# Routed expert layer with a low-rank second layer on one core: GpSimd begins behind the routing, the first tokens come on two queues, small tiles read their table and drain their outputs in another order

## The edit

GpSimd waits for the table before its first load, and drains its pipe once its sums are done. ScalarE starts two of the four token loads of the first tile; its other reads of the table (`routed`, six values) move behind its first weights. In small tiles SyncE reads the table between the loads of the slices rather than ahead of all of them. The second layer of the tile behind begins one slice sooner, and its last output moves from behind slice 7 to slice 5.

```diff
@@ sync: tile
-                here, after = expert(t), expert(t + 1)
-                ahead = batches(t + 1, n, PAD)
-                if back is not None:
-                    back_b = batches(back, n, PAD)
+                here = expert(t)
                 for j in range(NJ):
                     raw_free(t, j)
...
                     load_plain(here if k < NJ else after, k % NJ)
+                    if j == 1:
+                        ahead = batches(t + 1, n, PAD)
+                    if j == 4:
+                        after = expert(t + 1)
+                    if j == 5 and back is not None:
+                        back_b = batches(back, n, PAD)
@@ sync: start
-            load_x(0, batches(0, G, PAD))
+            for i in range(2):
+                batch = sp.value_load(table[0:1, T_SLOT + i:T_SLOT + i + 1], min_val=0, max_val=PAD)
+                sp.dma_start(x_raw[:, 0, i, :], xt[batch]).then_inc(x_in, 16)
@@ gpsimd
+            pool.wait_ge(table_ok, 1)
             for e in range(E):
                 for j in range(NJ):
                     add_weights(e, j)
+            pool.drain()
@@ tensor: tile
-                    if back is not None and j == 2:
+                    if back is not None and j == 1:
                         lora_a(back, n)
-                    if back is not None and 3 <= j < 2 + DC:
-                        outputs(back, n, j - 3, False)
-                if back is not None:
-                    outputs(back, n, DC - 1, False)
+                    if back is not None and 2 <= j < 2 + DC:
+                        outputs(back, n, j - 2, False)
                 down(t, n, NJ - 1, back)
@@ scalar: start
-            plan = routed(act)
+            act.wait_ge(table_ok, 1)
+            for i in range(2, G):
+                batch = act.value_load(table[0:1, T_SLOT + i:T_SLOT + i + 1], min_val=0, max_val=PAD)
+                act.dma_start(x_raw[:, 0, i, :], xt[batch]).then_inc(x_in, 16)
...
             weights(0, 0, W_PLAIN, 0)
+            plan = routed(act)
             act.wait_ge(x_in, 16 * G)
@@ scalar: tile
-                    if back is not None and j == 3:
+                    if back is not None and j == 2:
                         split_a(back, n)
-                    if back is not None and 4 <= j < 3 + DC:
-                        drain_output(back, n, j - 4, o_ps)
+                    if back is not None and 3 <= j < 3 + DC:
+                        drain_output(back, n, j - 3, o_ps)
...
-                if back is not None:
-                    drain_output(back, n, DC - 1, o_ps)
```

## What the kernel has to compute

```python
# x (128, 128, 512), cond (128, 8), E = 8 experts, H = 1024, R = 16
expert = argmax(cond, -1)                        # one expert for each of 128 batches
up   = einsum('bsd,bhd->bsh', x, W_up[expert])   + b_up[expert][:, None]
gate = einsum('bsd,bhd->bsh', x, W_gate[expert]) + b_gate[expert][:, None]
x = x + einsum('bsh,bdh->bsd', silu(up) * gate, W_down[expert]) + b_down[expert][:, None]
out = einsum('btc,oc->bto', x, W_base) + b_base
h = einsum('btc,erc->bter', x, As)
x = x + out + 2.0 * einsum('bter,eor,be->bto', h, Bs, cond)
```

## Baseline

| | us |
|---|---|
| median of 3 runs (lowest, highest) | 2597.93 (2596.06, 2601.48) |
| profiled execution, its own time | 2599.54 |
| its span in the trace | 2597.7 |
| TensorE busy in the span | 2545.3 (98%) |
| VectorE, ScalarE, GpSimd busy | 1968.5, 1537.4, 416.0 |
| table written (VectorE L1152) | 16.53 to 16.84 |
| four stretched VectorE operations of the routing, L1124, L1128, L1136, L1140 | 0.62, 1.23, 1.08, 1.18 |
| first conversion of weights, of tokens (ScalarE) | starts 21.59, 26.43 |
| first product of the layer (TensorE) | starts 28.44 |
| TensorE busy in 2408 to 2421, 2421 to 2446 (first tile of two batches) | 11.55, 22.25 |
| TensorE busy in 2490 to 2533, 2533 to 2576 (later tiles of two) | 42.76, 42.77 |
| eighth block sum of the first expert landed; its load issued | 130; 148.05 |

### One profiled run, no edit

The page is one execution under the profiler, slowest core; times in us unless marked ns, Lnnn a source line. Parts: engine busy times, 40 slices in busy tenths (PEclk is TensorE's granted clock), DMA queues, the critical chain, the costliest instruction groups (busy, mean ns, idle before and its releaser), DMA issues.

```text
span 2597.7 us, 56259 instructions
## 1 busy us (share of the span) xinstructions
PE 2545.3 (98%) x17912; PEld 2395.8 (92%) x17912; DVE 1968.5 (76%) x3235; ACT 1537.4 (59%) x2892; POOL 416.0 (16%) x580
## 2 busy tenths in 40 slices
PE   5999999999999999999999999999999999999998
PEld 4899999999999999999999999999999989999997
DVE  6888888888888887888888888877888864544554
ACT  3566566666666666666666666666666654443554
POOL 3322322222222222222222200000000000000000
PEclk9999999999999999999999999999999999999999
DMA  6766676667676667677667666555555564433554
GB/s 212 264 230 234 232 252 242 228 235 238 228 258 236 228 231 241 234 243 254 220 232 248 233 211 210 173 194 203 188 207 207 177 209 127 123 123 120 157 174 137
DMA packets 273517, 545.11 MB, mean 210 GB/s; under 512 B 69169, under 2 KB 74417, under 8 KB 273329
## 3 DMA queue, kind: packets, MB, share of 16 engines
q1 hardware_dynamic: 251808, 476.98, 54.9%
q0 software_dynamic: 21504, 67.13, 7.2%
q10 hardware_dynamic: 144, 0.28, 0.0%
HBM read 472.95 MB, written 71.30 MB: 210 GB/s over the span
## 4 chain that ended last, share of the span: by engine, by line
PE 93%; DVE 3%; issue 2%; ACT 1%; DMA 1%; SPq 0%; DVEq 0%; ACTq 0%
PE y_ps L597 9%; PE y_ps L599 9%; PE y_ps L598 9%; PE up_ps L597 8%; PE up_ps L599 7%; PE up_ps L598 7%; PE gate_ps L597 6%; PE gate_ps L598 6%; PE gate_ps L599 6%; PE pair_ps L597 6%; PE pair_ps L599 6%; PE pair_ps L598 6%; PE o_ps L597 2%; PE o_ps L599 2%; PE o_ps L598 2%
## 5 line engine op out<-in xcount | busy, mean ns | idle before, releaser
L1164 DVE TENSOR_TENSOR w_lo<-w_raw,w_hi 128x1792 fp32r<-128x1792 f32 (+1 forms) x281 | 515.0, 1833 | 154.0 <-ACT w_hi L837 150.1
L837 ACT ACTIVATE w_hi<-w_raw 128x1792 fp32r<-128x1792 f32 (+1 forms) x281 | 428.5, 1525 | 36.1 <-DMA w_bias<-we_dram 35.7
L597 PE MATMUL y_ps<-hid_hi,d_hi 128*128 128x512 f32 (+2 forms) x1120 | 422.3, 377 | 4.5 <-DVE hid_lo L1164 4.3
L599 PE MATMUL y_ps<-hid_hi,d_lo 128*128 128x512 f32 (+2 forms) x1120 | 420.7, 376 | 0.0
L598 PE MATMUL y_ps<-hid_lo,d_hi 128*128 128x512 f32 (+2 forms) x1120 | 420.1, 375 | 0.0
L597 PE MATMUL up_ps<-x_hi,w_hi 128*128 128x256 f32 (+2 forms) x1328 | 384.7, 290 | 14.7 <-DVE x_lo L1164 11.9
L599 PE MATMUL up_ps<-x_hi,w_lo 128*128 128x256 f32 (+2 forms) x1328 | 383.7, 289 | 0.0
L598 PE MATMUL up_ps<-x_lo,w_hi 128*128 128x256 f32 (+2 forms) x1328 | 383.5, 289 | 0.0
L597 PE MATMUL gate_ps<-x_hi,w_hi 128*128 128x256 f32 (+2 forms) x1120 | 324.4, 290 | 0.2 <-DVE gate L1421 0.2
L598 PE MATMUL gate_ps<-x_lo,w_hi 128*128 128x256 f32 (+2 forms) x1120 | 324.5, 290 | 0.0
L599 PE MATMUL gate_ps<-x_hi,w_lo 128*128 128x256 f32 (+2 forms) x1120 | 324.1, 289 | 0.0
(11 more groups left out here) (209 smaller groups left out, 6151.9 us busy)
## 6 DMA issues: line engine op xcount, KB each, us to landing
w_raw<-we_dram SPq DMA_DIRECT2D x433, 256.0 KB, 3.0
w_raw<-sums SPq DMA_DIRECT2D x208, 512.0 KB, 4.0
w_raw<-we_dram SPq DMA_DIRECT2D x208, 384.0 KB, 4.4
x_raw<-xt_dram SPq DMA_DIRECT2D x132, 256.5 KB
made<-we_dram POOLq DMA_DIRECT2D x64, 512.0 KB, 4.8
sums<-made POOLq DMA_DIRECT2D x256, 128.0 KB, 3.6
out<-late SPq DMA_DIRECT2D x128, 256.0 KB, 2.4
w_hi<-layer SPq DMA_DIRECT2D x105, 256.0 KB, 4.2
```

Of the source, the lines that this page charges most:

```text
L597: nc.tensor.matmul(ps, left_hi, right_hi, start=start, stop=False, skip_group_check=more)
L599: return nc.tensor.matmul(ps, left_lo, right_hi, start=False, stop=stop, skip_group_check=more)
L837: nc.scalar.activation(out, raw, ACT.Copy).then_inc(done, 1)
L1164: nc.vector.tensor_tensor(out, raw, hi, ALU.subtract).then_inc(done, 1)
```

## Forecast, written ahead of the run

With TensorE busy 98% of the span, only its stalls at the start and in the first tile of two could pay: -4.5 - 1.4 + 1.8, about -4 us, giving 2594 us, range 2589.5 to 2598.5.

## Timing with the edit

The kernel needs nearly the same time, 0.21% less.

| | before | after |
|---|---|---|
| median of 20 runs, us (lowest, highest) | 2599.69 (2595.71, 2603.71) | 2594.27 (2590.46, 2597.34) |
| profiled execution, its own time | 2599.54 | 2595.62 |
| span in the trace | 2597.7 | 2593.8 |
| first product of the layer starts | 28.44 | 23.35 |
| last product starts | 2586.82 | 2589.47 |

The ratio is 0.9979, with a 95% interval of 0.9973 to 0.9986: 5.5 us faster, 3.6 to 7.0. The last two lines hold the surprise. The last product starts 2.7 us later than before, although the first one starts 5.1 us sooner, and the gain comes behind the last product.

A forecast was written before the change was run, and what follows sets the result against it.

The forecast's parts named there:

- the change can only pay where TensorE stands: TensorE is busy 98% of the span, leaving the 28.4 us before its first product and the first tile of two batches.
- The start wins 4.5 us, all of it on the path: Before the first product: table 3.4 us sooner, token loads about 1.8 us sooner, not all arriving; 4.5 us won.
- Two queues shorten the issues: Four first token loads become two reads and two issues on each of two queues, ending about 1.8 us sooner.
- The later block sums hold up nothing: GpSimd's block sums come about 10 us later; the tightest had 18 us to spare, so nothing waits.
- The first tile of two wins 1.4 us: SyncE spends 3.2 us on reads before a load TensorE misses; about 1.4 of 4.2 us of stalls goes.
- The moved outputs cost 1.8 us: At tile ends, moving outputs from behind slice 7 exposes 0.5 us in each of three tiles of two; 1.8 us in all.
- The cover: Behind slice 7, 12 down products of slice 6, 0.106 us each, 1.3 us, cover the 1.8 us chain to hid_lo.
- The danger that the forecast named: Three exposed stalls of 2 us, each followed by 2 us at half clock: 12 us against 6 won, about 2604 us.

## Review

### Why the time was forecast and its make-up was not

The forecast was 2594 us, 4 us faster; 2594.27 us was measured, 5.5 us faster (3.6 to 7.0). The number holds, but the sum behind it does not: the largest term was missing and two others were off. That the time came out is luck. The 6.6 us that were left out more than made up for a start that was put 2.5 us too high and small tiles that were put 2.1 us too cheap.

**The main cause, which the forecast left out.** At the end of the kernel before, GpSimd's closing drain takes 6.61 us, and all other engines wait for it with nothing left to compute. With a drain behind GpSimd's sums, some 1,060 us sooner, the closing one takes 0.05 us. With that one instruction added to the kernel before, and nothing else, the time fell to a ratio of 0.9962 (0.9949 to 0.9975); with the whole change but for that instruction it was 0.9997 (0.9988 to 1.0006). A third pair agrees: the start's changes with the drain measured 0.9969 (0.9960 to 0.9978), without it 0.9989 (0.9979 to 0.9998). So the drain is worth all of what was won. The step that failed is the first one of the forecast: that the change can only pay where TensorE stands, ahead of its first product and in the first tile of two batches. It read the last product as the end. It never asked what lies between the last product at 2586.82 us and the end of the span at 2597.7, 10.9 us, though it saw that the change adds a drain. The view of the closing line, or the time from the last product to the end, would have shown it.

**"The start wins 4.5 us, all of it on the path": too much.** The mechanism was there. In the profiled execution of before, four VectorE operations of the routing took 0.62 to 1.23 us in place of 0.17, each ending within 0.04 us of the end of a GpSimd sum, and with GpSimd held back none is stretched. The Trainium skill, page "SBUF — State Buffer", section "SBUF: two separate sides", says that a VectorE operation with two inputs in SBUF and a GpSimd operation that reads SBUF exclude each other from a shared pair of ports: the one that starts first has the pair for its whole instruction, and the other waits. The ends of the four agree with that; that three of them began 0.3 to 0.5 us before their sum, while GpSimd was issuing a transfer, stays open. The size was a matter of chance. Whether the sums meet the routing hangs on when GpSimd's first load lands, and in three other traces with the start of before it landed over 2 us later: the table stood at 12.7 to 13.2 us rather than 16.5, and the first product came at 23.8 to 25.0 us rather than 28.4. How often the early landing comes, the four traces do not tell. Against those three, whose mean is 24.4, the four traces with the new start, mean 23.6, begin 0.8 us sooner. When the last full tile is done the four are 2.0 us ahead of the four with the old start by the means of the traces, and 1.1 us ahead if the latest of the old ones is left aside. With the start's changes alone the kernel measured 2.9 us faster, 0.5 to 5.5. So the start gives about 2 us in place of 4.5, and no run fixes it closer. Two queues shorten the issues as forecast, 2 reads and 2 loads on each, but the first product hardly follows: from the table to it the new starts took 10.4 to 11.3 us and the old ones 11.1 to 11.9, 0.7 us less by the means.

**"The later block sums hold up nothing": nearly.** In three of the four traces with GpSimd held back SyncE waits once for a block sum, 3.1 to 4.5 us, where no other trace has such a wait; TensorE shows none for the weights there. But the stretch from the first product to the last full tile varies by 8 us among traces of the same code there (2106.9 to 2114.6), which is why one trace against one trace shows 4.3 us of the start's gain lost on this way. That loss was not the change's doing as far as these traces tell: with the new start the stretch took 2108.7 to 2111.3, within the range of the old.

**"The first tile of two wins 1.4 us": about right, though one pair of traces hides it.** In the kernel after its fourth slice is loaded 1.3 us sooner, and the stall of 1.44 us there is gone. But the last weights that the tile converts came at 2441.47 us against 2441.61, and the stall for the hidden values at its end is 3.04 us against 2.07. Over all traces that stall is 2.0 to 2.8 us with the old small tiles and 2.2 to 3.0 with the new, and the stretch from the second layer of the last tile of three to the end of that stall took 51.4 to 54.0 us with the old (five traces, mean 52.2) and 50.0 to 51.4 with the new (three, mean 50.6). So this part wins 1.6 us, or 1.1 if the longest of the old is left aside.

**"The moved outputs cost 1.8 us": about twice that.** The cover was worked out with 0.106 us a matmul; in the trace of before the 12 start 0.117 us apart, which makes 1.4 us and leaves about 0.4 exposed. The three ends of tiles of two wait 0.45 us each in all three traces with the new small tiles. To this come a wait of 0.44 to 0.67 us for the low-rank sums in the first of them, and the tiles of three, which were forecast at "little": from the last full tile to the second layer of the last tile of three the traces need 259.5 us in place of 258.6. From the end of the stall in the first tile of two to the last product they need 144.0 us where the old ones need 140.1 to 141.2 (the two old traces at 140.1 have no stretch at half clock there, all three new ones do). At least 1 us of the difference is in none of the waits named; what it is stays open.

In all, the small tiles cost about 2.5 us in place of 0.4: by the traces, from the last full tile to the last product, 454.1 us as the mean of three (453.5 to 454.9) against 451.5 of five (450.2 to 453.8). By the times it is 1.0 us for the small tiles alone (ratio 1.0004) and 2.6 us between the change with and without them (0.9979 and 0.9969); the first is not clear of zero, and the intervals of the other two overlap.

**The sum as it should have been:** start -2, small tiles +2.5, closing drain -6.6, about -6 us, beside the -5.5 that were measured. The danger that the forecast named, that stalls of 2 us at the ends of three tiles, each followed by matmuls at half clock, would turn the whole to a loss, did not come: they were 0.45 us long, and the trace after has one stretch at half clock in the small tiles, at the first tile of two, as the trace before has, 3.4 us long in both. Open is what the 6.6 us of a first drain consist of. That a drain right behind the sums, alone, measured 9.9 us and one 800 us later 4.7 is no sign that the place matters: two other pairs with the drain right behind the sums differ by 5.2 and 4.7 us.

### What to carry to other kernels

Look at the end of a trace as at its start: take the time from the last product or the last landing to the end of the span, and ask which engine the others wait for; where it is a GpSimd that had its last work long before, drain it there. A gain read from one trace at a place where two engines meet by chance needs a second trace before it is entered in a sum. Work that is moved from the end of a stage to its middle may have been the cover of a latency there: put the latency beside what remains to cover it.

### What the runs showed of the hardware

GpSimd's first drain took 6.60 to 8.43 us wherever it stood: at the end (6.61), 800 us behind the last sum with the engine idle (6.60), or right behind it (7.19 and 8.43). A drain that followed took 0.04 to 0.05 us. In the traces that close with a long drain it took 6607 ns each time. The Trainium skill, page "GPSIMD Engine Reference", section "Instruction dispatch", says that the first call to a freshly loaded GpSimd kernel pays about 6 us (5.95 measured) for loading its code. A first drain of 6.6 us and a second of 0.05 would fit that; no run here shows what GpSimd does in these 6.6 us.

TensorE's granted clock fell from full (2.4 GHz) to half (1.2 GHz) for 3.4 us at the end of the first tile of two in five of the eight traces, with a stall of TensorE of 2.0 to 3.0 us there. In the three others it did not, with a stall of 2.1 to 2.8 us at the same place; in one of these three it fell for 3.4 us earlier in the tile, behind a stall of 1.9 us.
